# A new order table for a two-layer mixture-of-experts kernel, with transpositions and down projections placed freely, and one more hidden bank and gelu tile in its last half

**Profiler page.** The page is one execution under the profiler, slowest core; times in us unless marked ns, Lnnn a source line. Parts: engine busy times, 40 slices in busy tenths (PEclk is TensorE's granted clock), DMA queues, the critical chain, the costliest instruction groups (busy, mean ns, idle before and its releaser), DMA issues.

```text
span 416.4 us, 9851 instructions
## 1 busy us (share of the span) xinstructions
PE 329.0 (79%) x2994; PEld 271.7 (65%) x2994; DVE 254.3 (61%) x965; ACT 205.1 (49%) x565; POOL 228.1 (55%) x259
## 2 busy tenths in 40 slices
PE   6467320599996918899999988999998988999950
PEld 3145220489995918778998434598998856888840
DVE  3999989876986207954278888533997115121113
ACT  2224311385553513576965445568554544665620
POOL 7120205874877578876056266705377777773350
PEclk9869655589997977999999999999999999999985
DMA  7882256243155115113000421201023135231014
GB/s 234 291 304 78 74 172 221 73 158 106 36 175 153 38 52 154 34 46 51 2 27 21 125 79 28 52 8 34 15 80 57 53 98 159 49 52 32 27 45 151
DMA packets 18896, 37.97 MB, mean 91 GB/s; under 512 B 4520, under 2 KB 5000, under 8 KB 18848
## 3 DMA queue, kind: packets, MB, share of 16 engines
q1 hardware_dynamic: 12960, 25.18, 18.1%
q0 software_dynamic: 5888, 12.16, 13.2%
HBM read 28.08 MB, written 9.25 MB: 90 GB/s over the span
## 4 chain that ended last, share of the span: by engine, by line
PE 50%; DVE 18%; POOL 15%; issue 8%; DMA 7%; ACT 2%; POOLq 0%; ACTq 0%; SPq 0%; DVEq 0%
PE pY L697 18%; PE pA L697 14%; PE pH L697 14%; POOL ytok L1620 7%; POOL xrow L1612 5%; DMA xrow<-xtok,x_at 4%; POOL rstd L1573 2%; DVE st L1146 2%; PE pT L911 2%; DVE ysb L1498 2%; PE pA L701 1%; DVE hn L1267 1%; DVE w L1225 1%; ACT g L1109 1%; DVE mv L1149 1%
## 5 line engine op out<-in xcount | busy, mean ns | idle before, releaser
L1109 ACT ACTIVATE g<-pH,vecs 128x128 f32<-128x128 f32 x368 | 105.4, 373 | 90.2 <-PE pH L697 89.0
L1620 POOL DMA_INDIRECT ytok<-ysb,y_at x92 | 96.2, 1046 | 76.8 <-DVE ysb L1498 52.9
L1612 POOL DMA_INDIRECT xrow<-xtok,x_at x92 | 93.0, 1011 | 56.5 <-DVE x_at L1472 28.1
L697 PE MATMUL pY<-w,g 128*128 x736 | 104.1, 285 | 7.2 <-DVE ysb L1498 3.5
L697 PEld LDWEIGHTS pY<-w,g 128*128 128x128 f32 x736 | 93.2, 195 | 12.8 <-issue 9.3
L697 PE MATMUL pH<-xsT,w 128*128 128x128 f16 x1104 | 80.4, 224 | 0.2 <-ACT g L1109 0.2
L697 PEld LDWEIGHTS pH<-xsT,w 128*128 x1104 | 69.5, 100 | 5.6 <-issue 3.4
L1498 DVE TENSOR_SCALAR ysb<-pY,wt 128x128 f32<-128x128 f32 x92 | 26.3, 343 | 53.2 <-PE pY L697 53.1
L911 PE MATMUL pT<-ident,xrow 128*128 128x128 f16 x184 | 15.7, 227 | 27.8 <-DMA xrow<-xtok,x_at 27.4
L1117 ACT ACTIVATE g<-pH,vecs 128x512 f32<-128x512 f32 x32 | 22.0, 688 | 26.3 <-PE pH L697 24.5
L911 PEld LDWEIGHTS pT<-ident,xrow 128*128 128x128 f16 x184 | 11.9, 101 | 31.9 <-DMA xrow<-xtok,x_at 29.8
(11 more groups left out here) (213 smaller groups left out, 540.0 us busy)
## 6 DMA issues: line engine op xcount, KB each, us to landing
stage<-in_w SPq DMA_DIRECT2D x18, 256.0 KB, 3.0
w<-in_w SPq DMA_DIRECT2D x18, 256.0 KB, 6.8
yg<-ytok SPq DMA_DIRECT2D x16, 256.0 KB, 3.6
rows<-rows_dram SPq DMA_DIRECT2D x2, 1536.0 KB, 8.2
rows<-rows_dram SPq DMA_DIRECT2D x2, 1280.0 KB, 7.2
xtok<-hrow SPq DMA_DIRECT2D x8, 260.0 KB, 3.8
xrow<-xtok,x_at POOLq DMA_INDIRECT x92
ytok<-ysb,y_at POOLq DMA_INDIRECT x92
```

Of the source, the lines that this page charges most:

```text
L697: return nc.tensor.matmul(o, w, x, start=start, stop=stop)
L1109: last = S.activation(tc(g32[:, u % GR, :], c), tc(pH[u % 2], c), ACT.Gelu, bias=vecs[:, bass.ds(e * FC + b1(l * NE, c), 1)], scale=1.0 / ...
L1612: O.indirect_dma_start(out=xrow[:, ck % 2 * CH + PLACE[i], :], out_offset=None, in_=xtok[l][h], in_offset=bass.IndirectOffsetOnAxis(ap=x_a ...
L1620: O.indirect_dma_start(out=ytok[l][h], out_offset=bass.IndirectOffsetOnAxis(ap=y_at[:, h, i:i + 1], axis=0), in_=ysb[:, ck % 2 * CH + PLAC ...
```

**Old kernel.**

- median of 3 runs: 422.12 us
- lowest, highest: 421.83, 425.83 us
- the profiled execution: 418.15 us
- its span in the profile: 416.4 us
- TensorE (PE) matmuls busy: 329.0 us, 79% of the span
- VectorE (DVE) busy: 254.3 us
- ScalarE (ACT) busy: 205.1 us
- GpSimd (POOL) busy: 228.1 us
- granted TensorE clock, mean: 0.903

**Computes.**

```python
# layer 0
h = layernorm(x) * (1 + ca) + sa
x = x + ga * linear_attention(h)      # softmax over keys, a context of 32 x 32 per head
h = layernorm(x) * (1 + cb) + sb
out = sum over e of cw[e] * (gelu(h @ W1[e].T + b1[e]) @ W2[e].T + b2[e])   # cw: softmax of the top 2
x = x + gb * layernorm_affine(out + h)
# layer 1
h = layernorm(x) * (1 + ca) + sa
x = x + ga * (softmax(q k / sqrt(d)) v @ out_w.T + out_b)   # q, k, v in bands of fp16 and fp32
h = layernorm(x) * (1 + cb) + sb
moe = sum over e of w[e] * (gelu(h @ W1[e] + b1[e]) @ W2[e] + b2[e])        # two of eight
shared = mean over s of (gelu(h @ sW1[s] + sb1[s]) @ sW2[s] + sb2[s])
x = x + gb * (shared + moe)
```

**Change tried.** The table now has one entry for each unit, executed after the unit's up projection and gelu. It also places the transpositions of a chunk (`turn_x`), their copy (`turned_x`), the down projections (`down`), the copies of results (`keep_y`) and the shared experts' ends (`shared_cols`, `shared_turn`, `shared_add`), which the loop placed before. The order of nearly all other pieces is new too. Chunk sizes are kept per half, with the same values. From the first block of the last half (unit 89) on, hidden results rotate over three banks, the third being one that attention and the shared experts' transposition used, and gelu results over four tiles, the fourth being a tile of attention's normalised input. The tests of free buffers follow.

```diff
-SIZES = (1, 3, 4, 4, 4, 4, 3)
...
+SIZES = ((1, 3, 4, 4, 4, 4, 3),) * 4
+SIZE = [n for half in SIZES for n in half]
+CHUNK = [k for k, n in enumerate(SIZE) for _ in range(n)]
+PLACE = [b for n in SIZE for b in range(n)]
```

Of the table, the end of the entry before unit 0, the part around unit 12, and the last half's begin and end:

```diff
-            "route_weights 0 0, x_rows 0 0, x_rows 0 1, rank 0 0, place 0 0, load_eid_act 0 0, invert 0 0, "
-            "load_eid 0 0, split_lo 9, next_weights 8, next_rows 0, indices 0 0, split_lo 10, next_weights 9, "
-            "next_weights 10, split_hi 11, x_gblb 0 0, x_stats 0 2, gather 0 0 0, split_hi 12, "
-            "x_gblb 0 1, x_rstd 0 2, x_stats 0 3, split_hi 13, gather 0 0 1, modulate_tok 0 2"),
-    (-2, 0, "x_rstd 0 3, gather 0 0 2, h_stats 0 2, gather 0 0 3, modulate_tok 0 3, h_rstd 0 2, gather 0 0 4, "
-            "normalise 0 2"),
...
-    (13, 1, "gather 0 0 20, route_weights 0 1"),
-    (13, 2, "next_rows 1, next_weights 16, next_weights 17, x_rows 0 2, x_rows 0 3, gather 0 0 21, rank 0 1"),
-    (14, 0, "gather 0 0 22"),
...
+        "split_h 0 1, copy_h 0 1, x_stats 0 2, logits 0 1, split_lo 6, x_rstd 0 2, route_top 0 0, route_tanh 0 0, "
+        "route_weights 0 0, rank 0 0, x_stats 0 3, x_rows 0 0, x_rows 0 1, modulate_tok 0 2, x_rstd 0 3, "
+        "modulate_tok 0 3, place 0 0, load_eid_act 0 0, split_lo 7, invert 0 0, h_stats 0 2, load_eid 0 0, "
+        "indices 0 0, h_rstd 0 2, x_gblb 0 0, next_weights 5, next_weights 6, next_weights 7, next_rows 0, "
+        "x_gblb 0 1, gather 0 0 0, h_stats 0 3, gather 0 0 1, normalise 0 2, split_hi 8, h_rstd 0 3, turn_hn 0 2, "
+        "turn_x 0 0 0, turned_x 0 0 0, gather 0 0 2, turned_hn 0 2, normalise 0 3"),
...
+    (12, "scatter 0 0 7, turned_x 0 0 16, logits 0 3, split_lo 17, gather 0 0 22, down 11, route_top 0 1, "
+        "route_tanh 0 1"),
+    (14, "turn_x 0 0 20, route_weights 0 1, next_rows 1, rank 0 1, keep_y 11, next_weights 16, next_weights 17, "
+        "x_rows 0 2, x_rows 0 3, place 0 1, down 12, scatter 0 0 8, down 13, scatter 0 0 9, down 14, "
+        "scatter 0 0 10"),
...
+    (22, "gather 0 1 3, turned_x 0 1 0, down 20, scatter 0 0 16, down 21, scatter 0 0 17, down 22, turn_x 0 1 1, "
+        "keep_y 22, scatter 0 0 18"),
...
+    (26, "keep_y 23, down 24, scatter 0 0 22, down 25, gather 0 1 4, down 26, gather 0 1 5, y_load 0 0, keep_y 26, "
+        "y_load 0 1, gather 0 1 6, gather 0 1 7, gather 0 1 8, combine 0 0, gather 0 1 9, turn_x 0 1 4, "
+        "gather 0 1 10, combine 0 1, gather 0 1 11, turned_x 0 1 4, scatter 0 1 0, z_stats 0 0"),
...
+    (123, "scatter 1 1 16, down 119, down 120, scatter 1 1 17, down 121, scatter 1 1 18, down 122, scatter 1 1 19, "
+        "down 123, keep_y 122, shared_cols 123 3, scatter 1 1 20, shared_turn 3, scatter 1 1 21, shared_add 3, "
```

The buffers, their tests and the loop:

```diff
         def acc_t(g):
-            return bank[1][g % 2] if g // 2 else pT
+            return bank[1][0] if g // 2 else pT
+
+        def hidden(u):
+            v = u - first[(1, 1)]
+            return pH[u % 2] if v < 0 else (bank[1][1], pH[first[(1, 1)] % 2], pH[(first[(1, 1)] + 1) % 2])[v % 3]
+
+        def g_of(u):
+            v = u - first[(1, 1)]
+            if v < 0:
+                return g32[:, u % GR, :]
+            k = v % (GR + 1)
+            return g32[:, (first[(1, 1)] + k - 1) % GR, :] if k else hn[1][:, :, :].rearrange("p t d -> p (t d)")
+
+        def freed_down(u):
+            return u - GR + 1 if u < first[(1, 1)] else u - GR
+
+        def freed_gelu(u):
+            return u - 1 if u < first[(1, 1)] else u - 2
...
-            for u in range(min(u for u, _ in plan), max(u for u, _ in plan) + 1):
-                if 0 <= u + 2 < last and units[u + 2][0] == "block" and starts_chunk(units[u + 2][3]):
-                    do("turn_x", *units[u + 2][1:])
-                    do("turned_x", *units[u + 2][1:])
-                at(u, 0)
-                if 0 <= u < last:
+            for u in range(min(plan), max(plan) + 1):
+                if 0 <= u < len(units):
                     do("up_" + units[u][0], u, *units[u][1:])
                     do("gelu_" + units[u][0], u, *units[u][1:])
-                at(u, 1)
-                if 0 <= u - 2 < last:
-                    what = units[u - 2]
-                    do("down_" + what[0], u - 2, *what[1:])
-                    if what[0] == "block" and ends_chunk(what[3]):
-                        do("keep_y", u - 2, *what[1:])
...
+                for name, *args in plan.get(u, ()):
+                    if name in ("down", "keep_y"):
+                        unit_call(name, *args)
+                    else:
+                        do(name, *args)
...
             def up_block(u, l, h, i):
                 ck = chunk_no(l, h, i)
-                if starts_chunk(i):
+                if starts_chunk(l, h, i):
                     pe.wait_ge(sem("xsT"), ck + 1)
                 if u >= 2:
-                    pe.wait_ge(sem("gelu"), u - 1)
+                    pe.wait_ge(sem("gelu"), freed_gelu(u))
+                if u == first[(1, 1)]:
+                    pe.wait_ge(sem("x_at"), 4)
...
                 if u >= GR:
-                    act.wait_ge(sem("down"), u - GR + 1)
+                    act.wait_ge(sem("down"), freed_down(u))
```

More of the change, by code:

```diff
@@ L37 @@
 CH = 4
-SIZES = (1, 3, 4, 4, 4, 4, 3)
-NCH = len(SIZES)
-CHUNK = [k for k, n in enumerate(SIZES) for _ in range(n)]
-PLACE = [b for n in SIZES for b in range(n)]
+SIZES = ((1, 3, 4, 4, 4, 4, 3),) * 4
+SIZE = [n for half in SIZES for n in half]
+CHUNK = [k for k, n in enumerate(SIZE) for _ in range(n)]
+PLACE = [b for n in SIZE for b in range(n)]
 STG = 3
@@ L520, in nth_half, with block_no, place_of, in_chunk @@
             return l * 2 + h + 1
+        def block_no(l, h, i):
+            return (l * 2 + h) * NB + i
         def chunk_no(l, h, i):
-            return (l * 2 + h) * NCH + CHUNK[i]
+            return CHUNK[block_no(l, h, i)]
+        def place_of(l, h, i):
+            return PLACE[block_no(l, h, i)]
         def chunk_end(ck):
-            lh, k = divmod(ck, NCH)
-            return unit_of(lh // 2, lh % 2, sum(SIZES[:k + 1]) - 1)
-        def in_chunk(i):
-            return SIZES[CHUNK[i]]
-        def starts_chunk(i):
-            return PLACE[i] == 0
-        def ends_chunk(i):
-            return PLACE[i] == in_chunk(i) - 1
+            lh, i = divmod(sum(SIZE[:ck + 1]) - 1, NB)
+            return unit_of(lh // 2, lh % 2, i)
+        def in_chunk(l, h, i):
+            return SIZE[chunk_no(l, h, i)]
+        def starts_chunk(l, h, i):
+            return place_of(l, h, i) == 0
+        def ends_chunk(l, h, i):
+            return place_of(l, h, i) == in_chunk(l, h, i) - 1
         def y_done(ck):
-            return 16 * sum(SIZES[c % NCH] for c in range(ck % 2, ck + 1, 2))
+            return 16 * sum(SIZE[ck % 2:ck + 1:2])
         def mod_bank(k):
@@ L560, in do, with unit_call @@
                     steps[name](*args)
+            def unit_call(name, u):
+                kind = "_" + units[u][0] if name == "down" else ""
+                do(name + kind, u, *units[u][1:])
             plan = {}
-            for u, place, calls in PLAN:
-                plan[(u, place)] = [(name, *map(int, args)) for name, *args in (c.split() for c in calls.split(", "))]
-            def at(u, place):
-                for call in plan.get((u, place), ()):
-                    do(*call)
-            do("setup")
-            last = len(units)
-            for u in range(min(u for u, _ in plan), max(u for u, _ in plan) + 1):
-                if 0 <= u + 2 < last and units[u + 2][0] == "block" and starts_chunk(units[u + 2][3]):
-                    do("turn_x", *units[u + 2][1:])
-                    do("turned_x", *units[u + 2][1:])
-                at(u, 0)
-                if 0 <= u < last:
+            for u, calls in PLAN:
+                plan[u] = [(name, *map(int, args)) for name, *args in (c.split() for c in calls.split(", "))]
+            do("setup")
+            for u in range(min(plan), max(plan) + 1):
+                if 0 <= u < len(units):
                     do("up_" + units[u][0], u, *units[u][1:])
                     do("gelu_" + units[u][0], u, *units[u][1:])
-                at(u, 1)
-                if 0 <= u - 2 < last:
-                    what = units[u - 2]
-                    do("down_" + what[0], u - 2, *what[1:])
-                    if what[0] == "block" and ends_chunk(what[3]):
-                        do("keep_y", u - 2, *what[1:])
-                    elif what[0] == "shared" and what[2] == NSH * FC - 1:
-                        do("shared_cols", u - 2, what[1])
-                at(u, 2)
-                if 0 <= u - 4 < last and units[u - 4][0] == "shared" and units[u - 4][2] == NSH * FC - 1:
-                    do("shared_turn", units[u - 4][1])
-                    do("shared_add", units[u - 4][1])
-                at(u, 3)
+                for name, *args in plan.get(u, ()):
[3 more added lines that the diff above has]
+                        do(name, *args)
```

(47 more changed lines are left out.)

**Predicted.** TensorE was taken as nearly always busy at full clock from 340 to 400 us, with freedom earlier (20 to 100, 130 to 170 us). Gains of 2 + 2 + 3 = 7 us gave 415 us against 422.12, range 407 to 423.

**After the run.** The edit hardly moved the run time (+0.5%).

The changed kernel takes 423.36 us (median of 38 runs, 419.47 to 427.68) where the kernel before takes 421.38 us (38 runs, 417.40 to 426.83). The ratio is 1.005, with a 95% interval of 1.0027 to 1.0073: half a per cent slower, and the interval does not hold 1. The forecast was 415 us, with a range up to 423. A ratio here compares fast runs only and leaves out those over 1.5% above the fastest of their kernel, while medians are of all runs.

The account below looks back on a forecast made before the run.

Parts of the forecast that it names:

- Buffers, 2 us forecast: Last half: third hidden bank and fourth gelu tile remove about 2 us, from 1.8 us of gelu waits and small bubbles.
- Start, 2 us forecast: Start of expert blocks: three of four roots before the indices, weight splits deferred; POOL path 3.5 us shorter, 2 us gained.
- The late gather, 3 us forecast: At 118 us: the first half's last gather issues ahead of row and weight loads, gaining 3 us with the clock.
- The wait of 9.5 us: TensorE's wait for a gather at about 118 us: stays, because seven scatters still precede gather 7.
- The other side: Delayed down projections hold back result copies, scatters and later gathers; early gaps grow, about 427 us; slower by over 1%: 0.16.

**Why the prediction was wrong.**

The forecast was 7 us faster, 415 us; the kernel got 2.0 us slower, 423.36 against 421.38 us (ratio 1.005, 1.0027 to 1.0073).

**The main cause.** The new order takes fewer waits away than forecast, and loses them again in short gaps, the time that a matmul at full clock takes beyond its usual step. Up to the last matmul TensorE idles 70.2 us instead of 73.7 us, and loses 25.5 us instead of 20.0 us in gaps: 2.0 us more in all. The medians differ by as much, though one pair of traces is not that exact. 4.3 us of gaps stand where up projections follow up projections and down projections follow down projections, less 1.9 us that fewer switches from up to down save. Pairing the down projections in the kernel before raised the gaps from 20.1 to 27.0 us and idle time by 5.1 us, of which 4.4 us is waiting for gelu to empty a hidden bank, and cost 2.2% (429.12 us); where that kernel had no pairs, in the last half, the gaps stayed at 2.2 us. The reverse did not work: with each down projection put back two units behind its up projection in the new order, the gaps stayed at 26.0 us and the kernel took 464.89 us, mostly for new waits. In the last half, four kernels with the new order there lose 4.0 to 5.0 us in gaps and four with the old one 2.0 to 2.6 us, whatever precedes it; two of the latter have the new buffers. With the new order ahead of the last half and the old one in it, the time is that of the kernel before (ratio 0.999 without the buffers, 1.002 with them); the interval of the latter overlaps that of the changed kernel, so the last half's share is shown by the gaps and not by the time. That the rest of the 5.5 us, most of it in layer 0, has the same origin is inferred from the kernel with paired down projections and was not isolated.

**Buffers, 2 us forecast, none found.** The forecast took 1.8 us of waiting for gelu, found in a window from 295 us on, for a wait of the last half. That wait stood at 320 us, and the last half's first block ends at 343 us; behind 334 us the kernel before never waits for gelu. The row was read with its window and not with its time. With the old order in the last half and both buffers, that half took 57.6 us against 57.5 us from its first to its last down projection. Whether the buffers cost a little is open: with the old order throughout they gave a ratio of 1.0046 (1.0009 to 1.0083), which the trace ties to no wait and no gap, and behind the new order they cost nothing that can be told (0.999 and 1.002).

**Start, 2 us forecast.** The sign was wrong. The forecast gave the path 3.5 us on GpSimd, for three of four reciprocal roots computed before the indices, and took 1.5 us from it for VectorE. Only two of the four are ahead of the indices; the third starts when they come and holds the first gather back by about 1 us. The moved statistics and modulations, 5.6 us of VectorE, stand ahead of the ranking that makes the indices, and the first indices came 6.6 us later. It did not matter either: with everything ahead of the first block back in the old order the kernel took 422.65 us, the same within its interval (ratio 1.0046). In the changed kernel the first down projection still ended 4.4 us earlier than before.

**The late gather, 3 us forecast.** The mechanism was right and its worth was not. The last chunk of the first half is transposed without a wait, but a wait of 2.13 us appears at the chunk before it and one of 1.76 us for gelu remains, so that the half's last down projection ends at 148.5 us against 147.7 us: the lead of 4.4 us at the first block is gone.

**The wait of 9.5 us, said to stay.** It shrank to 4.1 us, as the first block of the second half came 8.8 us earlier. But it is the wait of the chunk of blocks 4 to 7 for a chain of scatters and gathers on GpSimd, and that chain ends later. The seven scatters still stand ahead of gather 7, as forecast, and in the new table gathers 4 to 6 come behind them too instead of among them: gather 7 was issued at 157.8 instead of 154.5 us. The chunk was transposed at 161.6 instead of 157.2 us, its first down projection ended only 0.9 us earlier, and layer 0's last one at 228.1 against 227.6 us. Filling this wait with other work did not shorten the chain that ends it.

**The other side.** The forecast named delayed down projections that hold back copies, scatters and gathers. Waits for gathers fell from 27.4 to 8.7 us, so this is not what happened. Nor did the last block indices, 6.5 us late, hold back the last half: with them back at 320.2 us, by the old order in the middle of layer 1, the kernel took 425.81 us, no faster.

What failed, then, is the sum itself. It added up waits of single places, each as if the end would move by it, and held a matmul's cost to be the same wherever it stands. Of the 7 us counted, idle time fell by 3.5 us, and the short gaps, which the forecast put at nothing, took 5.5 us.

**What to carry to other kernels.**

Before waits are traded for a freer order on TensorE, look at what the alternation gives: an order that goes up, down, up, down had fewer gaps between its matmuls here, and bunching the same instructions cost this kernel 2.2%, in gaps and in waits for a free bank together. Bunching does not cost everywhere, though: 13 of 21 pairs of up projections in the changed kernel lost nothing. When idle time falls and the kernel does not get faster, compare busy time for the same matmul count: here it rose by 8.2 us with 2994 matmuls in both. A wait counts towards a forecast only after its time stamp has been laid against the stretch where the change acts, and against what the next resource in the chain, here GpSimd, can deliver.

**What was not expected of the hardware.**

A single up projection at full clock steps by 56 ns per matmul of 128 x 128 in fp16, but the second of two in a row lost about 18 ns per matmul on average in the kernel with paired down projections (49 of 156 took over 68 ns and lost 2.8 us in all) and about 10 ns in the changed kernel. It comes in two kinds: in the changed kernel 13 of 21 second rows kept the step of 56 ns throughout (24 matmuls in 1.50 us), and eight lost all of the 2.8 us. The Trainium skill gives for such a pair of weight load and matmul, in TensorE: Matmul & The Clock Gate, Back-to-back issue gap, about 81 ns sustained and about 56 ns for the isolated gap; here whole up projections run at 56 ns, rows of 24 among them, and the measurement decides. The profile puts the idle time of the weight loads down to issue. All these weights are addressed through a register that holds the expert, and whether that is what issue is busy with was not tried.

Executions with the same instructions differ in how long the clock is at its lower level of 1.2 GHz: 4.5 and 10.1 us of loss on the same stretch of program. A difference of 2 us in one pair of traces says nothing until that is taken out.
